# Codebook layer: where the factor 2 is applied, the order of its first steps, and the squares of the codes

**Trace summary.** The page is one execution under the profiler, slowest core; times in us unless marked ns, Lnnn a source line. Parts: engine busy times, 40 slices in busy tenths (PEclk is TensorE's granted clock), DMA queues, the critical chain, the costliest instruction groups (busy, mean ns, idle before and its releaser), DMA issues. The chain is left out here.

```text
span 2457.1 us, 54639 instructions
## 1 busy us (share of the span) xinstructions
PE 2250.5 (92%) x20658; PEld 1029.6 (42%) x20659; DVE 1956.9 (80%) x2289; ACT 1416.9 (58%) x1887; POOL 297.8 (12%) x298
## 2 busy tenths in 40 slices
PE   4979999999799999999999999997996897977999
PEld 1434344444343333333333333333544566865333
DVE  5999889798799999999999999995994335835312
ACT  5342324320499999999999999981322114833522
POOL 4000000000000000000000000001550423643000
PEclk9989999999899999999999999998997898987999
DMA  5010012100610000000000000006212455434101
GB/s 222 1 22 32 15 42 50 44 18 1 130 39 10 11 11 11 11 10 11 11 11 10 11 10 11 11 2 244 113 32 84 150 173 192 147 126 137 27 1 69
DMA packets 90331, 139.01 MB, mean 57 GB/s; under 512 B 35425, under 2 KB 67297, under 8 KB 87649
## 3 DMA queue, kind: packets, MB, share of 16 engines
q1 hardware_dynamic: 80608, 104.07, 13.3%
q0 software_dynamic: 9472, 31.47, 4.2%
HBM read 88.32 MB, written 47.19 MB: 55 GB/s over the span
## 5 line engine op out<-in xcount | busy, mean ns | idle before, releaser
L1201 ACT ACTIVATE prob<-S 128x1024 f32<-128x1024 f32 x1024 | 951.4, 1069 | 63.3 <-PE S L1236 54.4
L1340 DVE TENSOR_TENSOR acc<-acc,prob 128x1024 f32<-128x1024 f32 x800 | 927.9, 1229 | 3.8 <-ACT prob L1201 3.8
L1236 PE MATMUL S<-Qst,Kst 128*32 128x512 f16 x8216 | 544.0, 382 | 22.9 <-ACT prob L1201 15.4
L1262 PE MATMUL PO<-prob,V 128*32 128x512 f32 x4096 | 534.7, 597 | 5.7 <-DVE X L1309 5.7
L1236 PEld LDWEIGHTS S<-Qst,Kst 128*32 128x32 f16 x8216 | 216.9, 97 | 473.4 <-issue 225.8
L435 PE MATMUL PT<-xflat,wreg 128*128 128x512 f16 x1440 | 317.1, 382 | 0.0
L847 DVE SCALAR_TENSOR_TENSOR X<-qpad,wd,X 128x1024 f32<-128x1024 f32 (+2 forms) x192 | 231.8, 1277 | 9.3 <-ACT X L542 8.8
L389 PE MATMUL PT<-xflat,wreg 128*128 128x512 f16 x960 | 220.4, 390 | 14.3 <-DVE wreg L788 8.2
L435 PEld LDWEIGHTS PT<-xflat,wreg 128*128 128x128 f16 x1440 | 140.4, 97 | 179.4 <-issue 8.1
L1262 PEld LDWEIGHTS PO<-prob,V 128*32 128x32 f32 x4096 | 126.8, 111 | 110.7 <-DVE X L1309 9.6
L1177 POOL TENSOR_TENSOR X<-X,rsum 128x512 f32 (+1 forms) x16 | 32.5, 2032 | 991.7 <-DVE rsum L1324 991.7
(11 more groups left out here) (322 smaller groups left out, 2444.2 us busy)
## 6 DMA issues: line engine op xcount, KB each, us to landing
qkv_by_expert<-qkvy SPq DMA_DIRECT2D x40, 384.0 KB, 3.1
Qst<-q_parts SPq DMA_DIRECT2D x68, 128.0 KB, 2.8
Kst<-k_parts SPq DMA_DIRECT2D x32, 256.0 KB, 12.8
wreg<-L_conv_W_dram SPq DMA_DIRECT2D x2, 3200.0 KB
qkvw<-qkv_w_dram SPq DMA_DIRECT2D x2, 3072.0 KB, 15.5
attended_by_expert<-zeros SPq DMA_DIRECT2D x5, 1024.0 KB, 32.4
projxs<-attended_by_expert SPq DMA_DIRECT2D x40, 128.0 KB, 2.1
X<-x_dram SPq DMA_DIRECT2D x4, 1024.0 KB, 8.5
```

The costliest lines, as they stand in the source:

```text
L1201: nc.scalar.activation(prob[:, k % PRING, :, :], S[:, k % RING, :, :], ACT.Exp, scale=SPLIT2).then_inc(exp_done, 1)
L1236: last = nc.tensor.matmul(S[r:r + HD, k % RING, hh, :], Kst[:, g * HG + h, m * P + r:m * P + r + HD], Qst[:, g, h, :], start=True, stop=True)
L1262: last = nc.tensor.matmul(PO[h * HD:(h + 1) * HD, :], V[:, m, (g * HG + h) * HD:(g * HG + h + 1) * HD], prob[:, u % PRING, h % 2, :], star ...
L1340: nc.vector.tensor_tensor(dst, a, prob[:, (g * UN + u) % PRING, :, :], ALU.add).then_inc(dve_add, 1)
```

**Timings so far.**

| | us |
|---|---|
| median of 3 runs (lowest, highest) | 2451.85 (2447.29, 2455.01) |
| the profiled execution's own time | 2458.9 |
| its span in the profile | 2457.1 |
| PE busy over the span | 2250.5 (92%) |
| DVE busy | 1956.9 (80%) |
| ACT busy | 1416.9 (58%) |
| POOL busy | 297.8 (12%) |

**Computes.**

```python
def _L1_conv_ref(x, embeddings):
    def encode(x, embeddings):
        xf = x.reshape(-1, x.shape[-1])
        dis = jnp.sum(xf * xf, axis=-1, keepdims=True) + jnp.sum(embeddings * embeddings, axis=0, keepdims=True) - 2.0 * jnp.matmul(xf, embeddings)
        indices = jnp.argmin(dis, axis=-1)
        return indices.reshape(x.shape[:-1])
    def decode(indices, embeddings):
        return jnp.take(embeddings.T, indices, axis=0)
    return decode(encode(x, embeddings), embeddings)

x = x + _L0_conv_ref(_gn(x), ...)      # convolutions and attention
x = x + _L1_conv_ref(_gn(x), L1_conv_embeddings)
x = x + _L2_conv_ref(_gn(x), ...)      # experts and windows
x = x + _L3_conv_ref(_gn(x), ...)      # convolution chain
```

**Patch.** The codes stay as they were loaded (E in place of E2). DVE writes the doubled scale and bias of the normalisation into a new tile `twice`, so xt holds twice the normalised tokens, and the sum of the squares of a token is scaled by -0.25 in place of -1. DVE squares the codes in two halves of 512, each counted up by itself, and PE sums each half as it is there, into D's half 1. ACT normalises the first four tiles ahead of the copy nee, and PE waits for that copy ahead of its second product instead of the first.

```diff
--- before.py
+++ after.py
@@ -1375,9 +1375,10 @@
         def sb(name, shape, dt):
             return ctx.enter_context(nc.sbuf_tensor(name, shape, dt))
 
-        E2 = sb("E2", [P, CC, K], F32)
+        E = sb("E1", [P, CC, K], F32)
         Esq = sb("Esq", [P, CC, K], F32)
         nee = sb("nee", [P, K], F32)
+        twice = sb("twice1", [P, 2, CC], F32)
         ones = sb("ones1", [P, P], F32)
         aggr = sb("aggr1", [P, CC, 2], F32)
         cols = sb("cols1", [P, 8, 2], F32)
@@ -1400,6 +1401,7 @@
         e_in = sem("l1_codes_in")
         ones_ready = sem("l1_ones")
         e_step = sem("l1_code_steps")
+        twice_ready = sem("l1_twice")
         ee_done = sem("l1_ee")
         nee_ready = sem("l1_nee")
         xt_ready = sem("l1_xt")
@@ -1419,7 +1421,7 @@
 
         @block.sync
         def _(sp):
-            sp.dma_start(E2[:, :, :], codes.rearrange("(c p) k -> p c k", p=P)).then_inc(e_in, 16)
+            sp.dma_start(E[:, :, :], codes.rearrange("(c p) k -> p c k", p=P)).then_inc(e_in, 16)
             load_weights(sp)
             sp.wait_ge(zeros_set, 1)
             per = zeros.shape[1]
@@ -1465,9 +1467,8 @@
         @block.scalar
         def _(act):
             gn_act(act, eps_col)
-            act.wait_ge(ee_done, KB)
-            nc.scalar.activation(nee[:, :], D[:, 0, :, :].rearrange("p k n -> p (k n)"), ACT.Copy, scale=-1.0).then_inc(nee_ready, 1)
             gn_wait(act)
+            act.wait_ge(twice_ready, 1)
 
             def norm(r, b, first):
                 i = r * RING + b
@@ -1475,7 +1476,7 @@
                     act.wait_ge(d_done, r * RING + (b - RING + 1))
                 for c in range(CC):
                     ins = nc.scalar.activation(xt[:, b, c, :], X[:, c, ds(r * (RING * P) + b * P, P)], ACT.Identity,
-                                               scale=cols[:, 0, c:c + 1], bias=cols[:, 1, c:c + 1])
+                                               scale=twice[:, 0, c:c + 1], bias=twice[:, 1, c:c + 1])
                 ins.then_inc(xt_ready, 1)
 
             def token_norms(r, b, first):
@@ -1483,10 +1484,13 @@
                 act.wait_ge(d_done, r * RING + (b + 1))
                 if not first:
                     act.wait_ge(nd_ready, r * RING + (b - RING + 1))
-                nc.scalar.activation(nxx[:, b, :], px[:, b % 2, 0:1], ACT.Copy, scale=-1.0).then_inc(nxx_ready, 1)
+                nc.scalar.activation(nxx[:, b, :], px[:, b % 2, 0:1], ACT.Copy, scale=-0.25).then_inc(nxx_ready, 1)
 
             for b in range(RING):
                 norm(0, b, True)
+            act.wait_ge(ee_done, KB)
+            nc.scalar.activation(nee[:, :], D[:, 1, :, :].rearrange("p k n -> p (k n)"), ACT.Copy, scale=-1.0).then_inc(nee_ready, 1)
+
             def copy_codes(r, b, first):
 
                 act.wait_ge(qt_done, r * RING + (b + 1))
@@ -1516,13 +1520,11 @@
         def _(pe):
             gn_pe(pe)
             pe.wait_ge(ones_ready, 1)
-            pe.wait_ge(e_step, 1)
             for k in range(KB):
+                pe.wait_ge(e_step, k + 1)
                 for c in range(CC):
-                    last = nc.tensor.matmul(D[:, 0, k, :], ones[:, :], Esq[:, c, k * NT:(k + 1) * NT], start=(c == 0), stop=(c == CC - 1))
+                    last = nc.tensor.matmul(D[:, 1, k, :], ones[:, :], Esq[:, c, k * NT:(k + 1) * NT], start=(c == 0), stop=(c == CC - 1))
                 last.then_inc(ee_done, 1)
-            pe.wait_ge(nee_ready, 1)
-            pe.wait_ge(e_step, 2)
 
             def products(r, b, early):
 
@@ -1536,7 +1538,7 @@
                 for k in range(KB):
                     part = slice(k * NT, (k + 1) * NT)
                     for c in range(CC):
-                        last = nc.tensor.matmul(D[:, b % 2, k, :], xt[:, b, c, :], E2[:, c, part], start=(c == 0), stop=(c == CC - 1))
+                        last = nc.tensor.matmul(D[:, b % 2, k, :], xt[:, b, c, :], E[:, c, part], start=(c == 0), stop=(c == CC - 1))
                 last.then_inc(d_done, 1)
 
             def transpose(r, b, early):
@@ -1549,6 +1551,8 @@
                 last.then_inc(qt_done, 1)
 
             for b in range(RING):
+                if b == 1:
+                    pe.wait_ge(nee_ready, 1)
                 products(0, b, b < 2)
             for b in range(RING):
                 products(1, b, False)
@@ -1563,10 +1567,11 @@
         @block.vector
         def _(dve):
             gn_vec(dve)
+            nc.vector.tensor_scalar(out=twice[:, :, :], in0=cols[:, 0:2, :], scalar1=2.0, scalar2=None, op0=ALU.mult).then_inc(twice_ready, 1)
             dve.wait_ge(e_in, 16)
-            nc.vector.tensor_tensor(Esq[:, :, :], E2[:, :, :], E2[:, :, :], ALU.mult).then_inc(e_step, 1)
-            dve.wait_ge(e_step, 1)
-            nc.vector.tensor_scalar(out=E2[:, :, :], in0=E2[:, :, :], scalar1=2.0, scalar2=None, op0=ALU.mult).then_inc(e_step, 1)
+            for k in range(KB):
+                part = slice(k * NT, (k + 1) * NT)
+                nc.vector.tensor_tensor(Esq[:, :, part], E[:, :, part], E[:, :, part], ALU.mult).then_inc(e_step, 1)
 
             dve.wait_ge(nee_ready, 1)
```

**After the run.**

| | before | changed |
|---|---|---|
| median of 14 runs each (lowest, highest) | 2454.11 (2447.29, 2457.07) | 2450.32 (2447.43, 2455.55) |
| span of the profiled execution | 2457.1 | 2450.5 |
| its own time | 2458.9 | 2452.3 |

The account below looks back on a forecast made before the run. PE was taken to bound the codebook layer's loop, busy for all 63.80 us. Earlier sums (1.15 us) plus removed idle time (2.66 us) gave 3.8 us, so 2451.85 - 3.8 = 2448.0 us, range 2443 to 2453.

Parts of the forecast that it names:

- the copy left PE's path: Head of the codebook layer: the first product no longer waits for the copy nee, giving back 2.66 us of PE idle.
- The loop keeps what the head gains: Codebook layer's loop: bound by PE, busy all 63.80 us, it keeps the head's 3.8 us to its end.
- the halves' 1.15 us: Head: squares in halves let PE start its sums about 1.15 us earlier, carried through to the sums' end.
- The doubling: Head: the doubling of the codes on DVE ran beside the sums and did not end the wait; no size given.
- The way to be slower: Loop: fewer head pauses bring half clock over two or three products, a 4 to 8 us loss; over 0.3% slower 0.06.

**Why the prediction came out as it did.**

Forecast were 2448.0 us, that is 3.8 us less, and no change beyond 0.3%. Measured were 2450.32 us against 2454.11, ratio 0.9984 (0.9977 to 0.9991), so 3.8 us less, with 2.2 to 5.6 us in the interval. That both say 3.8 us is luck: one of the two terms was about twice too large, and the layer's own gain in the traces is 3.2 to 3.7 us.

**The main cause: the copy left PE's path.** The kernel before copied the sums of the codes' squares on ACT (1.02 us), and only then normalised and squared the first tokens; PE stood idle for 2.66 us between the sums and its first product. Normalised ahead of the copy, the tokens are ready by then, and PE goes on without a pause. The forecast took 2.66 us for this. With the copy alone put back into its old place in the changed kernel the pause was again 2.66 us and the layer took 159.42 us, against 157.02 and 156.50 us in two profiles of the changed kernel; the time was then 0.9996 of before (0.9987 to 1.0005). And two kernels that squared the codes in one instruction, that differed in the copy's place alone, and whose squares began at the same point of the layer, had layers of 160.06 and 156.95 us, 3.11 us apart, of which 0.24 us were sums that happened to be shorter. This step held. It rests on the traces of the layer: the intervals of the whole times of the changed kernel and of the one with the copy put back overlap.

**The loop keeps what the head gains.** It was argued from PE's being busy for all of 63.80 us of the loop, with DVE next at 56.98. From the first product to the layer's end it is 144.20 us in the kernel before and 144.12 us in the changed one, and 144.10 to 144.23 us in five of the six profiles of the experiments. This step held for a gain. For a loss it was not the whole of it: with six more copies in the head PE's first product came 5.04 us later than before, and the layer was 7.44 us longer. The 2.4 us on top are TensorE's clock: after 8.14 us of idle time PE ran its first product at 0.55 of full speed, and it took 5.71 us where it takes 3.68.

**The step that failed: the halves' 1.15 us.** The forecast said that with the squares in two halves PE would start its sums 1.15 us earlier, and that this would carry through to the end of the sums. PE did start earlier, by 1.06 us as counted from the start of the squares. But the sums grew from 5.51 to 6.01 us, because the time that was won lies in a stretch at the half clock. Ahead of the sums PE had only two pairs of small matmuls, 0.6 us a pair, in over 12 us, and its granted clock in the sums is 0.50, which is 1.2 GHz, for the first 3.6 us in both kernels; one of the eight matmul records of the sums (a record is one matmul instruction in the trace) takes 0.85 us then and 0.43 us later, at 2.4 GHz. The clock rose at about the same time of the layer whether the sums began earlier or not: 11.5 us after the codes' load as a mean of three profiles with the whole square, 11.7 us as a mean of four with halves (11.1 to 12.4 us in all). So an earlier 1 us does the work of half a microsecond, and the end comes about 0.5 us earlier. Counted from the start of the squares, the mean difference at the sums' end was 0.54 us over these profiles, less than the 0.9 us by which one kind spreads. In whole times the halves do not show: with the squares in one instruction again and all else changed the kernel took 0.9979 of before (0.9971 to 0.9988).

That the clock makes the length of the sums was tested by itself: with three matmuls without use ahead of them the sums took 4.17 us instead of 6.01, and the first product came 11.47 us into the layer instead of 12.90 and 12.40 in two profiles, though PE began the sums 0.4 us later than in the first of them.

What stays open is what sets the point of the rise: in the seven profiles it came 3.7 to 6.1 us after the start of the sums, which took 5.51 to 6.72 us, and in two executions of the changed kernel at 4.7 and 5.2 us. The Trainium skill (TensorE: Matmul & The Clock Gate, section "What's actually happening") says that "the default state is throttled, and activity releases the throttle", and that the point at which it is released isn't tied to the kernel's own start and so varies from run to run. The traces agree with both: clock 0.50 at the start of the sums and 1.00 at their end, and a rise that does not follow the start of the sums and differs between two executions of one kernel, which took 6.01 and 6.26 us for them.

**The doubling.** The doubling of the codes on DVE was taken for work beside the path. With the doubling alone moved to the normalisation the layer took 160.06 us against 160.23, and the time was 0.9996 of before (0.9987 to 1.0005): it gives nothing by itself. This step held.

**The sum.** 2.66 + 1.15 = 3.8 us was forecast. The layer gained 3.21 us in one profile and 3.73 us in the other, against one profile of before, and the codes' load alone moves that by some tenths: the square began 4.85 to 5.68 us into the layer in one execution or another. In the first of them the gain of the head adds up so: 2.66 us of pause and 0.16 us by which the product's first record overlaps the sums' last, 0.56 us from the square's start to the sums' end, less 0.25 us by which the square began later (5.68 against 5.43 us into the layer), together 3.13 us. With the halves at about 0.5 us the sum would have been 2.66 + 0.54 = 3.2 us, 0.13%. Both sums lie in the interval of the time, so the times cannot tell them apart; the clock's rise in the traces speaks for the smaller. The way to be slower, a clock that falls in the loop because the head pauses less, did not happen: the loop's clock is 1.00. A long pause, not its absence, cost clock, in the kernel with six more copies.

**What to carry to other kernels.**

A copy that nobody needs yet, placed early in one engine's program, stands in front of work that the bounding engine waits for. Look at the idle time that the profile gives in brackets at the first instruction of a loop that one engine bounds: here the loop handed on what its start gained, 3.13 us at the first product and 3.21 us at the layer's end. An earlier start of matmuls that follow idle time may be worth only part of its microseconds while the clock stands at 0.50 (here, as a mean, about half); price it by the rows at that clock, or give PE something to do ahead of them. A gain of 3 us in 2450 is read from the stage, between two marks that both kernels have, and not from the difference of two spans, which here was 6.6 us.

**What was not expected of the hardware.**

- Two profiles of the changed kernel had sums of 6.01 and 6.26 us, and seven profiles of the kernels without extra matmuls 5.51 to 6.72 us, for the same eight matmul records. The kernel whose sums began earliest in its layer (6.21 us) had the longest ones: 6.72 us.
- A pause of 2.66 us ahead of a product left the clock high (3.68 us for the product), one of 8.14 us did not (5.71 us).
- In the changed kernel two DVE squares of 1024 columns took 2.78 us together, 1.23 us for the first and 1.63 for the second; where POOL was idle then, with the copy ahead of the normalisations, they took 2.35 and 2.36 us together. But overlap with POOL does not slow every square. The first half took 1.23 us with POOL's first square of the tokens beside it from 0.32 us on, and with the squares of the codes in one instruction that took 2.29 us with POOL and ACT at work beside it, the same as alone. POOL's instruction was the longer one there: 1.62 us, where it takes 0.61 us alone. So the instruction that was already running kept its length, and the one that began during it was longer: POOL's first by 1.01 us, DVE's second half by 0.4 us. That the later one waits for the earlier would fit; no run tests it by itself. The longer second half costs nothing here, since PE, at the half clock, has not come to it.
